# Output projection in a stage of its own after attention, with split operands; attention scores in whole fp32

### Which function is being tuned?

```python
B, S, HID = 32, 32, 512
D, HQ, HK = (128, 32, 8)
PAGES, PSIZE, NPP = (64, 32, 16)

q = rope(rmsnorm(einsum('bsd,ed->bse', x, Wq)))     # per head
k = rope(rmsnorm(einsum('bsd,ed->bse', x, Wk)))
v = einsum('bsd,ed->bse', x, Wv)
kc = k_cache[block_table].reshape(bsz, L, HK, D)    # L = 512
vc = v_cache[block_table].reshape(bsz, L, HK, D)
k_all = concatenate([kc, k], axis=1)                # 544 keys
v_all = concatenate([vc, v], axis=1)
# each key head serves 4 query heads
scores = einsum('bqhd,bkhd->bhqk', q, k_all) * SCALE
scores = where(valid, scores, -1e30)
probs = softmax(scores)
o = einsum('bhqk,bkhd->bqhd', probs, v_all).reshape(bsz, seqlen, HQ * D)
out = x + einsum('bse,de->bsd', o, Wo)
```

### Which lines change?

`attend` no longer projects. The scores take q and the keys as they were loaded, in whole fp32: two matmuls, of 288 and 256 keys, in place of six fp32r matmuls of 272. The key split on ACT and DVE, the q split in `qkv` and the second half of the q scratch fall away. The attention output of each tile is stored to a new scratch `o_s` in DRAM. A new stage `project` runs after `attend`: for each of 32 heads it loads the head's outputs for all 1024 tokens, splits them and the head's rows of Wo into two fp32r parts, and adds three matmuls of 512 columns for each of 8 token tiles into eight PSUM banks. The residual is added in the same banks with the first head, and the banks are copied and stored behind the last one.

```diff
@@ -668,11 +668,12 @@
         half_e = sb("half_e", [P, 4])
         rstd = sb("rstd", [P, 2, 4])
         rr = sb("rr", [P, 4, E])
-        qo = sb("qo", [P, 2, BT, 2, 4, S], F32R)
+        qvo = sb("qvo", [P, 2, 2 * E])
+        qo = qvo[:, :, 0:E].rearrange("p i (b h s) -> p i b h s", b=BT, s=S)
 
         kt = kn[:, :, 0:BT * 4 * S].rearrange("p i (b h s) -> p i b h s", b=BT, s=S)
 
-        vo = qo[:, :, :, :, :, :].rearrange("p i b l h s -> p i (b l h s)").rearrange("p i (l e) -> p i l e", l=2)
+        vo = qvo[:, :, :].bitcast(F32R).rearrange("p i (l e) -> p i l e", l=2)
         table = sb("table", [P, B * NPP], I32)
         prow = sb("prow_c", [P, 1], I32)
         prowf = sb("prowf_c", [P, 1])
@@ -760,7 +761,7 @@
                             .then_inc(qs_done[t % 2], 16)
                         return
                     sp.wait_ge(qt_done, g * NT + t + 1)
-                    sp.dma_start(q_s[:, BT * t:BT * (t + 1), g, :], qo[:, t % 2].rearrange("p b l h s -> p b (l h s)").bitcast(F32))\
+                    sp.dma_start(q_s[:, BT * t:BT * (t + 1), g, :], qo[:, t % 2].rearrange("p b h s -> p b (h s)"))\
                         .then_inc(qs_done[t % 2], 16)
 
                 def store_v(g, t):
@@ -836,13 +837,13 @@
                     nc.scalar.activation(woT[:, n, :], ptk[:, t % 2, :], ACT.Copy)\
                         .then_inc(ot_done, 1)
 
-                def q_hi(g, t):
+                def q_out(g, t):
                     s = g * NT + t
                     a.wait_ge(qt_full, s + 1)
                     if not (isinstance(g, int) and s < 2):
                         a.wait_ge(qs_done[t % 2], 16 * (g * HT + t // 2))
                     new_key = isinstance(g, int) and g >= GQ
-                    dst, done = (kt[:, t % 2, :, :, :], nk_done) if new_key else (qo[:, t % 2, :, 0, :, :], qt_hi)
+                    dst, done = (kt if new_key else qo)[:, t % 2, :, :, :], (nk_done if new_key else qt_done)
                     nc.scalar.activation(dst, pq[:, t % 2, :].rearrange("p (h b s) -> p b h s", b=BT, s=S), ACT.Copy)\
                         .then_inc(done, 1)
 
@@ -880,7 +881,7 @@
                             o_copy(g, t)
                         if t % 2 == 0 and more(g):
                             w_hi(g + 1, t // 2)
-                        transposes_of(g, t, kind, q_hi)
+                        transposes_of(g, t, kind, q_out)
 
                 groups(a, body)
 
@@ -891,14 +892,6 @@
                     at = slice(P * i, P * (i + 1))
                     nc.vector.tensor_tensor(wTl[:, g % 2, :, at], ptw[:, i % 2, :].rearrange("p (k m) -> p k m", m=P),
                                             wTh[:, g % 2, :, at].bitcast(F32), ALU.subtract).then_inc(wt_done, 1)
-
-                def q_lo(g, t):
-                    if isinstance(g, int) and g >= GQ:
-                        return
-                    dve.wait_ge(qt_hi, g * NT + t + 1)
-                    nc.vector.tensor_tensor(qo[:, t % 2, :, 1, :, :],
-                                            pq[:, t % 2, :].rearrange("p (h b s) -> p b h s", b=BT, s=S),
-                                            qo[:, t % 2, :, 0, :, :].bitcast(F32), ALU.subtract).then_inc(qt_done, 1)
 
                 nc.vector.memset(eps[:, :], EPS).then_inc(eps_set, 1)
                 for i in range(4):
@@ -960,7 +953,6 @@
                                 ge(dve, qt_full, s - 3)
                                 nc.vector.tensor_tensor(rr[:, t % 4, :], m1[:, i, :], m2[:, i, :], ALU.add)\
                                     .then_inc(rr_done[0], 1)
-                        transposes_of(g, t, kind, q_lo)
 
                 groups(dve, body)
 
@@ -1086,20 +1078,17 @@
     with ExitStack() as ctx:
         sb = lambda n, s, d=F32: ctx.enter_context(nc.sbuf_tensor(n, s, d))
         sem = lambda n: ctx.enter_context(nc.semaphore(n))
-        ident, woT, x1_s = keep["ident"], keep["woT"], keep["x1_s"]
+        ident, oo, o_s, o_stored = (keep[k] for k in ("ident", "oo", "o_s", "o_stored"))
         q_s, v_s, v_at, seqi = keep["q_s"], keep["v_s"], keep["v_at"], keep["seqi"]
         QR = REP * S
         VN = 3 * S
         kg = [keep["kg0"], sb("kg1", [P, NPP + 1, HK, PSIZE])]
         vg = [sb(f"vg{i}", [P, KC, HK * HD]) for i in range(2)]
-        kh = sb("kh", [P, 2, NKEY], F32R)
-        kl = sb("kl", [P, 2, NKEY], F32R)
         HH = HK // 2
-        qb = [sb(f"qb{i}", [P, HH, 2, 4 * S], F32R) for i in range(2)]
+        qb = [sb(f"qb{i}", [P, HH, 4 * S]) for i in range(2)]
         vn = sb("vn", [P, 2, HH * HD], F32R)
         assert GQ == HK
         table = sb("pages", [1, NPP], I32)
-        oo = sb("oo", [P, 2, HQ, P])
         row = sb("row", [P, 2, KC], I32)
         seqf = sb("seqf", [P, B])
         keyf = sb("keyf", [P, L], F16)
@@ -1112,14 +1101,11 @@
         nmax = sb("nmax", [P, 2])
         total = sb("total", [P, 2])
         inv = sb("inv", [P, 2])
-        res = sb("res", [P, KD, P])
-        ob = res[:, :, :].rearrange("p k t -> p (k t)")
 
         pS = ctx.enter_context(nc.psum_tensor("pS", [P, 2, 512], F32))
         pP = [ctx.enter_context(nc.psum_tensor(f"pP{i}", [P, 512], F32)) for i in range(2)]
         pN = ctx.enter_context(nc.psum_tensor("pN", [P, 512], F32))
         pO = [ctx.enter_context(nc.psum_tensor(f"pO{i}", [P, 512], F32)) for i in range(2)]
-        po = ctx.enter_context(nc.psum_tensor("po", [P, 512], F32))
 
         key_ready, const, table_full = sem("key_ready"), sem("const"), sem("table_full")
         k_full = [sem(f"k_full{i}") for i in range(2)]
...
@@ -1182,7 +1155,7 @@
                 def load_q(b, i):
 
                     ge(sp, s_done, HK * (b - 1) + HH * (i + 1))
-                    sp.dma_start(qb[i][:, :, :, :].rearrange("p g l n -> p (g l n)").bitcast(F32),
+                    sp.dma_start(qb[i][:, :, :].rearrange("p g n -> p (g n)"),
                                  q_s[:, bass.ds(b, 1), HH * i:HH * (i + 1)].rearrange("d o g x -> d (o g x)"))\
                         .then_inc(q_full[i], 16)
 
@@ -1193,12 +1166,19 @@
                         sp.dma_start(vn[S * n:S * (n + 1), i, :].bitcast(F32),
                                      v_s[l, bass.ds(b * S, S), HH * HD * i:HH * HD * (i + 1)]).then_inc(vn_full[i], 16)
 
+                def store_o(j, odd):
+
+                    sp.wait_ge(o_done, NU * (j + 1))
+                    sp.dma_start(o_s[:, :, bass.ds(P * j, P)], oo[:, odd, :, :]).then_inc(o_stored[odd], 16)
+
                 load_q(0, 0)
                 sp.dma_start(table[:, :], io["table"][1:2, :]).then_inc(table_full, 16)
 
                 def body(j, odd, more):
                     for m in range(BT):
                         b = BT * j + m
+                        if m == 1 and not first(j):
+                            store_o(j - 1, 1 - odd)
                         load_q(b, 1)
                         load_vn(b, 0)
                         if more or m < BT - 1:
@@ -1216,6 +1196,7 @@
                         load_vn(b, 1)
 
                 tiles(sp, body)
+                store_o(NT - 1, (NT - 1) % 2)
 
             @block.gpsimd
             def _(pool):
@@ -1235,8 +1216,6 @@
                 def body(j, odd, more):
                     for m in range(1, BT + 1 if more else BT):
                         load_v(BT * j + m, m % 2)
-                    ge(pool, out_stored, 16 * j)
-                    pool.dma_start(res[:, :, :], x1_s[:, :, bass.ds(P * j, P)]).then_inc(res_ready, 16)
 
                 load_v(0, 0)
                 tiles(pool, body)
@@ -1250,14 +1229,6 @@
                     nc.scalar.activation(pr[:, k % 4, 0:NKEY], pr[:, k % 4, 0:NKEY], ACT.Exp, bias=nmax[:, i:i + 1], scale=-1.0,
                                          accum_out=total[:, i:i + 1]).then_inc(exp_done, 1)
 
-                def k_hi(j, k):
-
-                    u, m, h = NU * j + k, k // HK, k % HK
-                    if h == 0:
-                        ge(a, k_full[m % 2], KEY_LOADS * (HALF_BT * j + m // 2 + m % 2))
-                    ge(a, s_done, u - 1)
-                    nc.scalar.activation(pages(kh[:, k % 2, :]), kg[m % 2][:, :, h, :], ACT.Copy).then_inc(kh_done, 1)
-
                 def copy_t(j, k):
 
                     u, i = NU * j + k, k % 2
@@ -1271,32 +1242,19 @@
                         u, i, m, h = NU * j + k, k % 2, k // HK, k % HK
 
                         a.wait_ge(pv_done, u + 1)
+                        if k == 0:
+                            ge(a, o_stored[odd], 8 * (j - odd))
                         nc.scalar.activation(oo[:, odd, REP * h:REP * (h + 1), S * m:S * (m + 1)],
                                               pO[i][:, 0:QR].rearrange("p (r s) -> p r s", s=S), ACT.Copy).then_inc(o_done, 1)
                     return copy
-
-                def store(t):
-
-                    a.wait_ge(proj_done, HQ * (t + 1))
-                    nc.scalar.activation(ob, po[:, :], ACT.Copy).then_inc(ob_ready, 1)
-                    a.wait_ge(ob_ready, t + 1)
```

(186 more changed lines are left out.)

### What did one profiled run look like?

The page is one execution under the profiler, slowest core; times in us unless marked ns, Lnnn a source line. Parts: engine busy times, 40 slices in busy tenths (PEclk is TensorE's granted clock), DMA queues, the critical chain, the costliest instruction groups (busy, mean ns, idle before and its releaser), DMA issues. The chain is left out here.

```text
span 1697.4 us, 30890 instructions
## 1 busy us (share of the span) xinstructions
PE 1587.8 (94%) x9054; PEld 1245.0 (73%) x9054; DVE 1071.6 (63%) x2648; ACT 884.9 (52%) x2577; POOL 364.9 (21%) x421
## 2 busy tenths in 40 slices
PE   7799999998888888899789999999999999999999
PEld 6677776445666666688688888878888788888885
DVE  4211111513888888885489778777787777777770
ACT  2211110103555555564478767667776677777661
POOL 1100000001555555462202211112111111111100
PEclk9899999998999999999799999999999999999999
DMA  4300010102656656666888767676776767767730
GB/s 159 84 23 23 23 76 4 38 25 75 194 183 200 202 192 211 208 195 206 294 258 281 238 219 233 225 221 224 221 235 223 222 221 226 232 223 234 230 113 19
DMA packets 206426, 293.36 MB, mean 173 GB/s; under 512 B 28392, under 2 KB 151432, under 8 KB 206280
## 3 DMA queue, kind: packets, MB, share of 16 engines
q1 hardware_dynamic: 185368, 219.24, 40.9%
q0 software_dynamic: 19072, 69.21, 11.8%
q10 hardware_dynamic: 1840, 3.16, 0.5%
HBM read 232.82 MB, written 58.72 MB: 172 GB/s over the span
## 5 line engine op out<-in xcount | busy, mean ns | idle before, releaser
L1399 PE MATMUL pO<-pT,vg 128*128 128x128 f32 x2048 | 270.4, 275 | 0.3 <-DMA vn<-v_s 0.2
L1414 PE MATMUL po<-woT,oo 128*128 128x512 f32 x512 | 260.3, 611 | 0.4 <-ACT oo L1274 0.4
L1399 PEld LDWEIGHTS pO<-pT,vg 128*128 128x128 f32 x2048 | 252.6, 192 | 0.7 <-DMA vn<-v_s 0.4
L1250 ACT ACTIVATE pr<-pr,nmax 128x544 f32<-128x544 f32 x256 | 191.9, 750 | 76.2 <-DVE nmax L1320 76.2
L1320 DVE CUSTOM_DVE_ANT_0 pr<-pS,mask 128x544 f32<-128x544 f32 x256 | 185.6, 725 | 61.4 <-PE pS L1377 46.3
L1053 PE MATMUL pp<-wTh_q,xh 128*128 (+1 forms) x384 | 162.1, 422 | 42.5 <-DVE kg L945 29.0
L1385 PEld LDWEIGHTS pP<-ident,pr 128*128 128x128 f32 x1024 | 123.8, 142 | 105.5 <-issue 105.4
L1375 PE MATMUL pS<-kh,qb 128*128 128x272 f32 x512 | 169.8, 332 | 24.0 <-DVE nmax L1320 10.0
L984 POOL TENSOR_TENSOR kg<-kg,woT 128x256 f32<-128x256 f32 x160 | 151.4, 967 | 171.5 <-DVE kg L945 168.7
L1328 DVE TENSOR_TENSOR kl<-kg,kh 128x544 fp32r<-128x544 f32 x256 | 184.2, 720 | 4.6 <-ACT kh L1259 4.6
L1259 ACT ACTIVATE kh<-kg 128x544 fp32r<-128x544 f32 x256 | 168.1, 657 | 14.7 <-DMA kg<-kc_s 5.6
(11 more groups left out here) (171 smaller groups left out, 2967.3 us busy)
## 6 DMA issues: line engine op xcount, KB each, us to landing
kg<-kc_s SPq DMA_DIRECT2D x512, 128.0 KB, 2.3
q_s<-qo SPq DMA_DIRECT2D x64, 512.0 KB, 3.2
qb<-q_s SPq DMA_DIRECT2D x64, 512.0 KB, 3.5
vn<-v_s SPq DMA_DIRECT2D x192, 64.0 KB, 2.6
kn<-in_L_cond_k_cache_dram SPq DMA_DIRECT2D x16, 512.0 KB, 5.3
kc_s<-ko SPq DMA_DIRECT2D x16, 512.0 KB, 4.1
on<-in_L_cond_Wo_dram SPq DMA_DIRECT2D x8, 1024.0 KB, 6.1
v_s<-qo SPq DMA_DIRECT2D x16, 512.0 KB, 3.3
```

Source lines behind the costliest of these rows:

```text
L1250: nc.scalar.activation(pr[:, k % 4, 0:NKEY], pr[:, k % 4, 0:NKEY], ACT.Exp, bias=nmax[:, i:i + 1], scale=-1.0, accum_out=total[:, i:i + 1] ...
L1399: nc.tensor.matmul(out, vg[m % 2][:, c, HD * h:HD * (h + 1)], pT[:, i, P * c:P * (c + 1)], start=(c == 0), stop=False)
L1414: nc.tensor.matmul(po[:, :], oo[:, odd, n, :], woT[:, n, :], start=(n == 0), stop=(n == HQ - 1))\
```

### What were the times without the change?

| what | value |
|---|---|
| median of 3 runs | 1699.78 us (1697.71 to 1700.39) |
| span of the profiled execution | 1697.4 us |
| PE busy | 1587.8 us (94%) |
| DVE busy | 1071.6 us (63%) |
| ACT busy | 884.9 us (52%) |
| 1300 to 1400 us (attention): PE, DVE, ACT busy | 95.9, 73.6, 68.3 us; DMA share 0.69, 221 GB/s |
| 880 to 940 us (first tile): DVE idle before its masked copy | 1.8 us in 23 units |
| 600 to 700 us (q projection): PE, DVE, ACT busy | 84.3, 84.5, 51.0 us |
| last tile's projection (1669.66 us on), 53 records | 0.43 us each |

### What did the forecast say?

The matrix engine was taken to bound the attention loop. The loop saves about 194 us, the tail costs 171 more, net 23 less; the q projection saves 20: 1700 - 23 - 20 = 1657 us, range 1635 to 1690.

### Did it help?

New time over old: 1.0139, so slower.

The changed kernel takes 1722.75 us (median, 1717.88 to 1726.51) against 1699.24 us before: ratio 1.0139, 95% interval 1.0124 to 1.0154, so 1.4% slower. The profiled execution has a span of 1724.5 us.

A forecast was written before the change was run, and what follows sets the result against it.

The forecast's parts named there:

- The last stage and the changeover: After attention: matmuls 175 us, residual 7, changeover (last tile's store, loads behind it, split) 18, final copy and store 3; 203 total.
- A unit of the loop: One batch entry and key head in attention: transposes 0.46, scores 0.99, values 0.95, so 2.40 us against 3.15 before.
- a start of 0.08 us: In a unit's scores: estimated start time added to about 0.91 us for two whole fp32 matmuls.
- The waits at borders between batch entries: Attention loop: waits at batch borders raise a unit from 2.40 to say 2.45 us; 256 units save about 194 us.
- The rival that was named: Attention loop: DMA at 286 GB/s instead of 221, keys late, 2.65 us a unit, about 1708 us; slower given 0.10.
- The q projection: Before attention: q split of 0.68 us leaves DVE in 64 tiles, shortening PE's 42 us idle by 20 us.

### Why was the prediction wrong?

Forecast were 1657 us; measured were 1722.75 against 1699.24 us, 1.4% slower. The main cause is the supply of the attention loop: with the shorter units, the loads of q were issued too late, behind a store of 4096 pieces and behind 16 key pages. TensorE waited for loads of q and new values, 47 us in the profile, and ran at a lower granted clock behind the long waits. With the output scratch laid out so that a tile's store writes runs of 16 KB instead of 512 bytes, the kernel took 1684.8 us. With q and the new values loaded from ACT's queue as well, it took 1659.0 us. These two edits touch no arithmetic and take away the whole slowdown and 40 us more.

- **The last stage and the changeover: right.** Forecast were 203 us from the last attention output to the end, against 32 before. Measured were 203.6 against 31.4: 16.0 for the changeover (forecast 18), and 187.6 for the stage and its store (forecast 185, from a pitch of 0.23 us of an fp32r matmul of 512 columns in the q projection).
- **A unit of the loop: right in size.** The forecast put a unit without waits at 2.40 us. An undisturbed unit took 2.44: 0.95 for the values as forecast, and 1.49 for transposes and whole fp32 scores, where the forecast had 0.46 + 0.99 = 1.45. The 0.46 left out the fifth transpose, 0.11 us; a start of 0.08 us, put down to the scores, happened to make up most of it.
- **The waits at borders between batch entries: the step that failed.** The forecast put them at 0.05 us a unit, 13 us in all, without timing the loads against the shorter unit. The loop took 720.0 us, 2.81 a unit, where 256 undisturbed units are 625: what came on top, for the most part waits and slower units behind them, was 95 us, of which 28 are left with both edits (652.6 us). So the loop was 111.8 us shorter than before and not 194. The missing 82 us, less the 13 us by which the first score came sooner than forecast, are 69, where the forecast was off by 66. (The loop before averaged 3.25 us a unit, 831.8 over 256, and not the forecast's "about 3.2"; with 2.45 a unit it would have been 205 us shorter.)
- **The rival that was named: right in kind, mis-sized, and with the wrong mechanism.** The strongest way to end slower was late data, at 2.65 us a unit and 1708 us, given a chance of only 0.10. It was told as keys that come late for lack of bandwidth, 286 GB/s against 221; what came late was q. The loop ran at 277 GB/s with no wait for data behind the first score once the two edits were in, and at 251 GB/s with 47 us of such waits without them. With no stores in the loop at all the kernel took 1681 us, within the noise of the 1685 with long runs, so the store's bytes cost a few us at most. The store's pieces of 512 bytes, which the forecast did name, cost 38 us: a q load's issue right behind a store of 4096 pieces took 6.22 us instead of 0.35, and pushed the 16 key pages and the next q load behind it. The rest lay in how early the q loads were issued and in which queue.
- **A long wait costs more than its length, which the forecast had no term for.** A 6.26 us wait cost about 9.3: the unit behind it took 4.87 us and the next 2.89, at a mean granted clock of 0.61. Seven of these, one behind each store in the loop, make about 59 us by the timeline. Only 38 came back with long runs; one wait for q of 3.2 us, and others of up to 1.8 us for q and new values, were left at borders between batch entries.
- **The q projection: right in direction, short in size.** Without the q split on DVE the first score came 33.3 us sooner, about 32 of it after the first matmul of the projection; the forecast was 20. TensorE's idle time ahead of the projection's matmuls, the wait that the forecast named, fell by 20.2 us (42.5 to 22.3); where the other 12 us come from stays open.
- **The parts of the change.** With only the scores' part on the kernel before, the time was 1692.5 us, 0.4% faster: the q projection gave 33 us, and the longer units took 22 back (3.33 us instead of 3.15 for an undisturbed one). Moving the projection out of the loop then cost 30 us as it was done, and it gains 33 us with the two edits (1692.5 to 1659.0).

What stays open: loading q and the new values from ACT's queue both issued the border's q load earlier (10.0 us ahead of its use instead of 7.6, medians) and let q loads land sooner (3.0 us instead of 5.1), and no run tells how the 26 us divide. Moving the store to ACT's queue with its 4096 pieces unchanged took 1696.3 us, 11 more than long runs from SP's queue. That pieces also take time of the DMA engines fits this, but no run priced it by itself.

### What carries over to other kernels?

When work leaves a loop, time the loads against the new, shorter step: read from the queue's timeline when the last load of a step is issued and how long it takes to land, and compare it with the step (with long runs about 14 us of issues and 5 to 8 of landing against 19.5 us for 8 units). A bulk store that shares a queue with latency-critical loads should be few long runs, and small loads that are needed first shouldn't be issued behind a stream of large ones. A mean rate in GB/s didn't tell any of this.

### What did the runs show of the hardware?

- The number of pieces of a store shows in the issue of the next DMA in that queue: behind 2 MB in 4096 pieces of 512 bytes up to 7.6 us, behind the same 2 MB in 128 runs at most 0.42 us. The Trainium skill ("DMA: Bandwidth & Descriptors", "Specifications") gives 512 bytes as the least transfer for the full rate. The last tile's store, with no key loads beside it, landed in 8.7 us in such pieces and in 7.4 in runs of 16 KB; inside the loop the pieces cost the kernel 38 us over the runs.
- Loads of 256 KB landed in 3.0 us (median) from a queue that carried only them and the new values, and in 5.1 us from the one that also carried the key pages.
- Behind 6.26 us without work TensorE's granted clock was 0.50, and a unit of 2.44 us took 4.87.
- Five transposes and a whole fp32 product of 128 by 544 columns took 1.49 us of TensorE; the transposes with six fp32r matmuls of 272 columns 1.29. So dropping the split cost TensorE 0.2 us a unit and spared DVE 0.72 and ACT 0.66.
